# Writing out the six middle passes of a fused attention and expert kernel in place of a loop

### Which function is being tuned?

```python
x = L0_attn_z                                    # 8 x 512 x 128, float32
x = x + attn(layernorm(x))                       # 16 heads of 8, softmax over all 512 keys, projection, own residual
x = x + ffn(layernorm(x))
# ffn(x): h = rms(x) * n1_w; q, k, v; q and k rms-normalised for each head
#         causal softmax attention, output projection, its first 32 columns set to 0, residual
#         xf = rms(x) * n2_w; router softmax over 4 experts, top 2, weights renormalised
#         moe = sum_e wts[:, e] * expert_e(xf)   # hidden sizes 128 and 256, gelu or silu
#         moe[:, :, :32] = 0; return x + moe
```

### What does the change do?

The loop of six passes becomes six slots of one pass each. Each slot has its own base counts, so every value that a wait compares with is a Python integer when the program is built. The tasks, their order, the buffers and the compute instructions stay the same. The program holds six copies of the middle pass for each engine.

```diff
 def slots():
     for times, order in (
             (1, start + second_half(True, False, False)),
             (1, first_half(False, True, True) + second_half(True, False, True)),
-            (SEQS - 2, first_half(True, True, True) + second_half(True, True, True)),
+            *[(1, first_half(True, True, True) + second_half(True, True, True)) for _ in range(SEQS - 2)],
             (1, first_half(True, True, False) + second_half(False, True, True)),
             (1, first_half(True, False, False) + second_half(False, True, False))):
...
 class Now:
-    def __init__(self, slot, j=None):
-        self.slot, self.j, self.n = slot, j, 0
+    def __init__(self, slot):
+        self.slot, self.n = slot, 0

     def count(self, value, per):
-        return value if self.j is None else self.j * per + value
+        return value
...
     def first_seq(self):
-        return self.j is None and self.slot.done.get(self.slot.order[self.n], 0) == 0
+        return self.slot.done.get(self.slot.order[self.n], 0) == 0
...
 def walk(engine, part):
     for slot in SLOTS:
-        if slot.times == 1:
-            now = Now(slot)
-            for now.n, task in enumerate(slot.order):
-                part(now, *task)
-        else:
-            with engine.Fori(0, slot.times) as j:
-                now = Now(slot, j)
-                for now.n, task in enumerate(slot.order):
-                    part(now, *task)
+        now = Now(slot)
+        for now.n, task in enumerate(slot.order):
+            part(now, *task)
```

More of the change, by code:

```diff
@@ L251, in __init__ @@
         self.done = {}
-        assert times == 1 or all(self.per[n] % 2 == 0 for n in ("wide", "score"))
     def after(self):
@@ L263, in place @@
         first += (self.earlier.times - 1) * per
-        if self.times > 1:
-            own = self.base[name] - self.per[name] + self.index[name][self.order.index(task)]
-            assert own == first, (name, task, own, first)
         return first, self.per[name]
```

### What does the profiler show before the change?

How to read it: one execution, slowest core, us unless ns; L and a number is a source line. 1 busy time by engine, 2 the same in 40 slices (tenths; PEclk the granted TensorE clock), 3 DMA queues, 4 the chain that set the end, 5 groups by cost and what they waited for, 6 DMA issues and landing times.

```text
span 1529.5 us, 24767 instructions
## 1 busy us (share of the span) xinstructions
PE 1221.3 (80%) x8370; PEld 612.5 (40%) x8370; DVE 1005.2 (66%) x2361; ACT 790.5 (52%) x916; POOL 189.4 (12%) x239
## 2 busy tenths in 40 slices
PE   1795689888787897878977887878978789878877
PEld 1333234433443434524444344434335244454544
DVE  1675878786487847786567865877467875754522
ACT  1274275546454683647545574546736476453252
POOL 8103001210030100210012100301002010110000
PEclk8599799989998999989999899989999899978688
DMA  2000000000000000000000000000000000000000
GB/s 67 8 1 8 0 1 1 9 0 1 9 1 8 1 1 9 8 1 1 1 9 8 1 1 9 8 1 1 1 9 1 1 1 1 8 1 1 7 1 7
DMA packets 12652, 8.19 MB, mean 5 GB/s; under 512 B 1129, under 2 KB 12526, under 8 KB 12526
## 3 DMA queue, kind: packets, MB, share of 16 engines
q1 hardware_dynamic: 12526, 6.50, 1.5%
HBM read 4.40 MB, written 2.10 MB: 4 GB/s over the span
## 4 chain that ended last, share of the span: by engine, by line
PE 41%; DVE 23%; issue 19%; ACT 8%; DVEq 6%; POOL 3%; POOLq 0%; DMA 0%; ACTq 0%
DVE neg_max L846 10%; PE score L1076 9%; PE pv L1118 7%; PE wide L1157 7%; DVEq L745 6%; PE wide L1103 5%; PE score L1169 4%; ACT probs L697 3%; PE turn L984 2%; ACT k_t L681 2%; PE wide L1060 1%; DVE x L947 1%; PE score L1079 1%; ACT room L719 1%; DVE bn L760 1%
## 5 line engine op out<-in xcount | busy, mean ns | idle before, releaser
L846 DVE TENSOR_REDUCE neg_max<-score 128x1 f32<-128x512 f32 (+3 forms) x1024 | 562.6, 586 | 239.4 <-PE score L1079 162.8
L697 ACT ACTIVATE probs<-wide 128x1024 f32<-128x1024 f32 (+3 forms) x512 | 430.9, 863 | 372.2 <-PE wide L1103 197.1
L1076 PE MATMUL score<-k_t,q_t 128*128 128x512 bf16 (+3 forms) x1024 | 369.1, 377 | 173.6 <-DVE neg_max L846 119.7
L1076 PEld LDWEIGHTS score<-k_t,q_t 128*128 128x128 bf16 x1024 | 100.8, 100 | 502.0 <-DVE neg_max L846 348.6
L1103 PE MATMUL wide<-q_t,k_t 128*128 128x512 bf16 (+3 forms) x1024 | 283.4, 349 | 15.4 <-ACT probs L697 6.4
L1118 PE MATMUL pv<-probs,v_one 128*32 128x512 f32 (+3 forms) x2048 | 241.8, 545 | 1.0 <-ACT probs L697 0.8
L1103 PEld LDWEIGHTS wide<-q_t,k_t 128*128 128x128 bf16 x1024 | 97.0, 100 | 97.4 <-ACT probs L697 29.1
L687 ACT ACTIVATE q_t<-turn 128x1024 bf16<-128x1024 bf16 x64 | 65.4, 1022 | 95.7 <-PE turn L1090 95.6
L1079 PE MATMUL score<-mask_qk,id_b 128*128 128x128 bf16 x512 | 113.1, 226 | 0.0
L1106 PE MATMUL wide<-mask_kq,id_b 128*128 128x128 bf16 x512 | 105.1, 226 | 0.0
L1157 PE MATMUL wide<-att_t,wt 128*128 128x512 f32 x144 | 76.0, 669 | 12.0 <-ACT k_t L681 6.8
(11 more groups left out here) (156 smaller groups left out, 1408.5 us busy)
## 6 DMA issues: line engine op xcount, KB each, us to landing
x<-in_L_attn_z_dram SPq DMA_DIRECT2D x8, 256.0 KB, 2.9
out_dram<-x SPq DMA_DIRECT2D x8, 256.0 KB, 2.3
room<-in_L_ffn_e_l_dram SPq DMA_DIRECT2D x2, 256.0 KB
room<-in_L_ffn_e_up_dram SPq DMA_DIRECT2D x2, 128.0 KB
room<-in_L_ffn_e_w_dram SPq DMA_DIRECT2D x2, 128.0 KB
room<-in_L_ffn_e_l_dram SPq DMA_DIRECT2D x2, 128.0 KB
room<-in_L_ffn_e_down_dram SPq DMA_DIRECT2D x2, 128.0 KB
room<-in_L_attn_w_qkv_dram SPq DMA_DIRECT2D x1, 192.0 KB
```

Of the source, the lines that this page charges most:

```text
L697: nc.scalar.activation(probs[:, i % RING, 2 * half:2 * half + 2, c0:], wide[buf][:, :, c0:], ACT.Exp).then_inc(wide_free[buf], 1)
L846: nc.vector.tensor_reduce(neg_max[:, layer, qb, h:h + 1], score[buf][:, 0:width], AX.X, ALU.max, negate=True).then_inc(score_free, 1)
L1076: ins = nc.tensor.matmul(score[buf][:, 0:width], q_t[layer][:, h // 2, P * qb:P * (qb + 1)], k_t[layer][:, h % 2, h // 2, 0:width], start= ...
```

### How fast was the old version?

| what | value |
|---|---|
| time, median of 3 runs (lowest to highest) | 1522.45 us (1521.93 to 1526.52) |
| profiled execution, first to last instruction; no other time of it is listed | 1529.5 us |
| mean granted TensorE clock, as a share of full speed | 0.915 |
| instructions in the profile | 24767 |
| TensorE matmul busy | 1221.3 us (80%) |
| TensorE weight load busy (overlaps) | 612.5 us (40%) |
| VectorE busy | 1005.2 us (66%) |
| ScalarE busy | 790.5 us (52%) |
| GpSimd busy | 189.4 us (12%) |
| chain of waits, by share | TensorE 41%, VectorE 23%, issue 19%, ScalarE 8%, VectorE's drains 6% |
| waits ahead of score weight loads (L1076) for "issue", whole span | 103.4 us, 145 times |
| instruction packets in the whole span, large queue | 81, 1.33 MB |
| instruction packets from 240 to 1300 us, large queue | 64, 1.05 MB |

### What happened to the run time?

New time over old: 0.988, so faster.

The written-out kernel took 1504.46 us (median of 4 runs, 1501.32 to 1511.0), the kernel before 1523.16 us (4 runs, 1521.93 to 1526.52). The ratio is 0.988 with a 95% interval of 0.9846 to 0.9915: about 18.7 us faster, half of the 36 us forecast.

What follows compares the result with a forecast made beforehand. Six middle passes make up most of the span, neither TensorE nor VectorE saturated, TensorE waiting mostly for the reduction, then issue. Jumps 18.7, slower clock 8 and register arithmetic 10 sum to 37 us off 1522.45: 1486 us, range 1462 to 1508.

Steps and rivals of the forecast that it cites:

- The jumps: At the five jumps back at the loop's end, 18.7 us of issue lies on the path and goes.
- The clock term: Behind the long jumps TensorE runs slower for a while: an estimated 2 us at each of four, 8 us.
- The register arithmetic: Making waited-for values in registers costs 27 us in six middle passes, a third to a half on the path: 10 us.
- less, if: The gain is less than 37 us if the register arithmetic is hidden behind earlier work.
- The other side, code loading: Straight code stalls TensorE 0.76 us for each of 64 large instruction packets in the middle passes, 49 us: 1534 us; slower 0.05.

### Why the gain was right in direction and half its size

The main cause of the measured outcome: taking away the five jumps back at the loop's end gave about 28 us, and the same edit put the wait for the scores ahead of the loads of ScalarE's exponential table, which took 10.9 us back. The 28 us were measured in two ways. Between the traces of the two kernels, ScalarE's start behind the five jumps gains 28.0 us on its start ahead of them. And written out with the table loads early, as they are in the loop, the kernel took 1497.44 us beside 1525.94 for the kernel before, 28.5 less. The 10.9 us are the written-out kernel as it is, 1508.33 us, against the same kernel with the two waits ahead of the exponential exchanged, 1497.44, on one chip. What is left there is 28.5 - 10.9 = 17.6 us; the first group of runs gave 18.7 (1523.16 to 1504.46).

**The jumps, right.** The prediction put them at 18.7 us of issue plus an estimated 2 us at each of four for the slower TensorE behind them, 26.7 together. They gave 28.0 by the traces: the gaps, another 1.9 to 2.5 us at each of the four long ones, and 0.15 us at the second, the short one. The clock term was real. Behind the first jump the granted clock was 0.74 from 416 to 421 us, where TensorE was busy for 1.23 of 5 us, and 0.58 from 421 to 426; eight value matmuls took 1.94 us there, and 1.07 written out, where the clock is 1.00, the upper of its two levels. Around the second jump it was 1.00 from 594 to 604 us. During the first gap of 3.77 us VectorE and GpSimd stood still and ScalarE ended 1.6 us into it, so the gap could be read as a loss without a discount. A loop of two trips with three passes written out in each, which kept registers in its waits and one jump of five, took 1499.63 us beside 1526.89 for the kernel before.

The Trainium skill ("Runtime: NRT & Kernel Launch", section "Instruction fetch mechanics") says that a taken branch whose target is outside the instructions at hand must first load them. The trace agrees as far as it goes: at each of the five jumps are 2.58 to 4.33 us in which TensorE waited for nothing else that the profile shows, and two large instruction packets load from 416 to 421 us, where the written-out kernel loads none from 408 to 424. That TensorE waited for these packets is not shown.

**The register arithmetic, wrong.** The prediction counted 10 us for it, from the waits for issue ahead of the score matmuls: 11.4 us a pass in the loop against 6.9 in the passes outside. The step that failed is that comparison. With every wait a constant the middle passes still had 10.0 us a pass. With early table loads they had 63.7 us in six passes without registers, and 63.3 with registers in the two-trip loop (66.6 less the 3.3 of its one jump). The times agree: on one chip the two-trip loop took 1499.63 us and the written-out kernel with early loads 1495.72, and the 3.9 us between them hold the last jump too. So the arithmetic was hidden, as the prediction had allowed with its "less, if". The passes outside do other work beside the scores; whether that is why their waits are shorter was not tested.

**The table loads, not in the sum.** The prediction had the change take away two things, the jumps and the arithmetic, and put everything else at nothing. That step failed too. The exponential has two waits, for its ring of probabilities and for the scores. It carries one itself, and the other stands on an instruction ahead of it, with the load of the exponential's table in between. In the loop the wait ahead of the load was the one for the ring, which was over early, and the load ran in the time in which ScalarE was idle (2.8 us of idle time before 25 loads). Written out, it was the one for the scores (34.7 us). In the second pass the exponential behind each of the four loads came 0.8 to 1.4 us later by it; 2.54 us of that were left behind a pass's experts, 15.2 in six passes. Less than that was left in the time, 10.9 us: between the traces with late and early loads 0.6 to 2.1 us of it came back in the first half of the next pass. By what, was not settled.

The Trainium skill ("ScalarE: Activation LUTs", section "What ACT_TABLE_LOAD costs") gives 1283 ns for such a load. The traces agree: every load in them has 1283 ns. The same section of the Trainium skill adds a drain of about 1380 ns for each switch. The trace has no room for it: in the kernel with early loads a load starts at 528.18 us, 0.02 us behind the activation ahead of it, takes 1.28 us, and the next activation starts at 529.48. The measurement decides.

**The other side, code loading, refuted.** A slower kernel had been priced at a stall of 0.76 us for each of the 64 large instruction packets of the middle passes, 49 us. Straight code loaded fewer of them in the whole span, 68 in place of 81, and with early loads it ran at 0.9792 and 0.9819 of the kernel before in two groups of runs.

One expectation behind the result fell too. The loop of before with the two waits exchanged, so that its table loads came late, was expected to take 15 us more; it took 0.65 more (1527.54 against 1526.89, ratio 1.0009, 0.9984 to 1.0035). The loads were late there as well (27.5 us of idle time). Why that costs this loop so little was not settled: in the one trace of it the six passes did end 7.7 us later, and the passes behind the loop made up 7.6. In the loop of two trips, with one jump in place of five, the same exchange cost 7.0 us, between two groups of runs.

### What carries over to other kernels?

Price a hardware loop by its jumps back, with the slower clock behind each: 5.6 us apiece here (28.0 for five), and a loop of few trips with several passes written out keeps most of the gain (0.9827 with one seam left). Do not price the register arithmetic of waits by comparing stretches with different work. When an edit changes how waits are expressed, look at which instruction carries each of them: ahead of a table load should stand the wait that is over early, and the activation behind the load should carry the one that ends last.

### What did the runs show that was not expected?

- An instruction that the source does not write, here the load of an activation table, can stand between two waits that the source writes ahead of one activation. The order of the two in the source decided which wait the load stood behind, once both compared with constants: 34.7 us of idle time ahead of 25 loads with the scores' wait written last, 0.4 us with it written first. In the loop, with register values, it was the other way round: 2.8 us with the scores' wait last, 27.5 us with it first.
- The same lateness cost 10.9 us in straight code, 7.0 us in a loop of two trips (between two groups of runs) and 0.65 us in a loop of six, where the interval reaches from 2.4 us less to 5.3 us more. The cause of the last was not found.
- TensorE's slow stretches behind the jumps went; those in the middle of a pass stayed, at least in part. In the second middle pass the granted clock was 0.70 from 483 to 492 us and 0.54 from 492 to 501 before; the matching stretches of the written-out kernel, 478 to 487 and 487 to 496 us, had 0.95 and 0.67, and with early loads, 476 to 485 and 485 to 494 us, 0.85 and 0.62.
